# A GNN chain of four stages: the pipeline's first and last ticks ordered by graph, with lent buffers

## The chip, the cores and the metric

The kernel runs on one core of one Trainium2 chip. The metric is the time of one execution on the device in microseconds (us), taken as the median of several runs. The engines of the core work from queues of their own, in order: TensorE (PE, matrix products and transposes into PSUM banks), VectorE (DVE), ScalarE (ACT, activations and copies), GpSimd (POOL) and SyncE (SP, which issues the transfers). They wait for one another by counting semaphores.

## The reference

The input is x of 16 graphs, each with 512 nodes of 128 features, and one adjacency matrix `adj` (512 x 512) for all graphs. Four layers follow, each with a residual and a layer norm over the features:

```python
x = layernorm(x + L0(x))   # GRU, 5 steps: m = adj @ h; z, r = sigmoid(.); hv = tanh(.); h = (1-z)*h + z*hv
x = layernorm(x + L1(x))   # graph attention: h = x @ W; e = leaky(h@a_src + (h@a_dst)^T), masked by adj;
                           # softmax over rows; elu(attn @ h)
x = layernorm(x + L2(x))   # x@W0 + adj@x@W1.. + adj^2@x@W2.. + adj^3@x@W3.. (both Chebyshev stacks use adj)
x = layernorm(x + L3(x))   # e = p_i + q_j, normed over the whole 512 x 512, times adj plus adj, leaky,
                           # softmax over axis 1 (the columns); sigmoid(alpha @ x)
```

The kernel computes all of it in float32, and products of the recurrence and one product of L2 as three passes over high and low parts.

## The kernel before

The program has two parts. The **GRU part** takes 80 slots (16 graphs x 5 steps) in groups of four graphs. `slots` runs, for each slot, a list of stages with a lead in slots; an engine's list is its order of work. On PE a slot holds `messages` of the slot three ahead, `to_natural` (four transposes of the new state into `ps_t`), `z_sum`, `candidate_sum`, `candidate_part`, `state_part` and `r_sum`. In the last group's last step (`slot.final`) stages that would belong to a 17th group are left out. PSUM banks have two names: `ps_m` is banks 0 and 1, which are called `A0` and `A1` in the second part.

The **tick part** (from line 424) does L1, L2 and L3 for one graph after another as a software pipeline. `ticks(eng, order)` (L255) takes for each engine one list of (stage, lag, arguments). In tick t each stage of the list works on graph t - lag, if there is one, so the order inside a tick is the same in all 21 ticks, and the first and last ticks have holes. Up to six graphs are under way:

- lag 0 and 1: `x1_turn` (transposes), `project` (h and the two attention terms), `near_row` (one term spread over partitions), `scores` (DVE: add the mask, row maximum), `shifts`, `line_exps` (ACT: two exponentials per block, the leaky branch being the larger), `probabilities` (DVE: maximum of both, row sum), `prob_turns` (16 transposes in four blocks), `prob_cols` (ACT copies);
- lag 2: `attend`, `scaled_rows`, `elu_exp`, `elu_relu`, `elu_residual`, `moments_of(b, 1)`, `root` (POOL: power -1/2), `normalise(b, 1)`, `x2_high` (ACT) and `x2_low` (POOL);
- lag 3 and 4: `once` (adj @ x2, 12 matmuls), `x2_turn`, `weigh`, `g_rows`, `twice` (adj squared times gN), `moments_of(b, 2)`, `normalise(b, 2)`, `pair_terms`, `pair_means`, `pair_spread`, `pair_sums`, `pair_variance`, `pair_root`, `column_terms`, `pair_row`, `normed` (ACT), `edge_scores`, `leaky`, `column_shifts`, `edge_exp` (ACT), `column_inverse`, `shares`;
- lag 4 and 5: `gather`, `sigmoid`, `sigmoid_residual`, `moments_of(b, 3)`, `centres`, `normalise(b, 3)` (ACT); SP then stores the graph.

`last_group` (DVE) holds the layer norm of L0 for graphs 13 to 15, spread over the first three ticks. `adj_square` (PE, L424) computes adj squared in four column blocks of four f32 matmuls (512 columns each) in ticks 1 and 2, into banks C0 and C1, from `edge` (which holds adj until then) and `adjT`; ACT copies them to `adj2T`.

Each of these stages has one buffer or one bank, and its waits count graphs: `scores(b + 1)` overwrites `state` and reads bank A2, so `near_row(b + 1)` waits until graph b's turned probabilities are copied from A2, and `pair_means(b + 1)` waits for graph b's `sigmoid`, which reads the same bank C0. `gatN` and `x3N` have two buffers each.

Of the kernel before, what the change touches and what calls it, by code (L numbers as in the profile page):

```python
# [6 lines left out]

# [5 lines left out]
F32 = mybir.dt.float32  # L13
# [39 lines left out]
def build(nc, x_nat, x_tr, adj_nat, adj_tr, keep_pack, temp_pack, out):  # L53
# [7 lines left out]
    with ExitStack() as ctx:  # L61
# [24 lines left out]
        prob = state  # L86
# [28 lines left out]
        product = wide("product", [2, NT, D])  # L115
# [26 lines left out]
        row_max, s_max, s_leak, shift = (sb(n, [NT]) for n in ("row_max", "s_max", "s_leak", "shift"))  # L142
        bias_1, bias_s, row_sum, row_inv = (sb(n, [NT]) for n in ("bias_1", "bias_s", "row_sum", "row_inv"))
        pq_mean, pq_dev, pq_dev2 = sb("pq_mean", [2]), sb("pq_dev", [NT, 2]), sb("pq_dev2", [NT, 2])
        pq_squares, e_var, e_rstd = sb("pq_squares", [1]), sb("e_var", [1]), sb("e_rstd", [1])
        c_norm, c_one = sb("c_norm", [NT]), sb("c_one", [NT])
        col_max, col_neg, col_shift = sb("col_max", [NT]), sb("col_neg", [NT]), sb("col_shift", [NT])
        pq_cols = sb("pq_cols", [NT, 2])
        col_sum, col_inv = sb("col_sum", [NT]), sb("col_inv", [NT])
# [105 lines left out]
        def ticks(eng, order):  # L255

            def tick(t, odd):
                for stage, lag, *args in order:  # L260
                    b = t - lag
                    if 0 <= b < B:
                        turn[0] = (odd + lag) % 2
                        stage(b, *args)
            deepest = max(lag for stage, lag, *args in order)
            for t in range(B + deepest):
                tick(t, t % 2)
# [40 lines left out]
        def _(pe):  # L308
# [105 lines left out]
            def to_natural(slot):  # L414
                wait(pe, h_ready, slot.q + 1)
                wait(pe, hN_lo_ready, S + slot.q - 1)
                if not (slot.final and slot.s >= 2):
                    wait(pe, hN_hi_ready, S + slot.q - 1)
                transposes(ps_t[slot.i], hT[slot.s]).then_inc(h_turned, 1)

            slots(pe, ((messages, 3), (to_natural, 0), (z_sum, 2), (candidate_sum, 1), (candidate_part, 2),
                       (state_part, 3), (r_sum, 2)))

            def adj_square(b):  # L424

                for j in (2 * b, 2 * b + 1) if isinstance(b, int) and b < 2 else ():
                    if j == 0:
                        pe.wait_ge(adjN_loaded, 16)
                        pe.wait_ge(hN_lo_ready, SLOTS + S)
                    if j >= 2:  # L430
                        pe.wait_ge(adj2_copied, j - 1)
                    for q in range(NT):
                        last = mm((C0, C1)[j % 2][:, :], edge[:, q, j * P:(j + 1) * P], adjT[:, q, :],
                                  start=(q == 0), stop=(q == NT - 1))
                    last.then_inc(adj2_ready, 1)
# [5 lines left out]
            def x1_turn(b):  # L441
                wait(pe, x1_done, b + 2)
                wait(pe, u_copied, b - 2)
                transposes(B1, flat_(one(b))).then_inc(x1_turned, 1)

            def near_row(b):

                wait(pe, projection_copied, b + 1)
                wait(pe, probs_copied, b * NT)
                for t in range(NT):  # L450
                    last = nc.tensor.transpose(A2[:, t * P:(t + 1) * P],
                                               of_graph(gatN)[:, t, D + 1:D + 2].to_broadcast([P, P]), ident)
                last.then_inc(near_ready, 1)

            def project(b):
                wait(pe, x1_copied, b + 1)
                wait(pe, probs_copied, b * NT - 1)
                for t in range(NT):
                    psum = A1[:, t * (D + 2):(t + 1) * (D + 2)] if t < NT - 1 else B1[:, 0:D + 2]
# [3 lines left out]
            def prob_turn(j):  # L463
                for t in range(NT):
                    last = nc.tensor.transpose((A0, A2, A1, A2)[j][:, t * P:(t + 1) * P],
                                               prob[:, t, j * P:(j + 1) * P], ident)
                last.then_inc(probs_turned, 1)

            def prob_turns(b):
                wait(pe, probs_ready, b * NT + NT)  # L470
                wait(pe, rows_scaled, b)
                prob_turn(0)
                prob_turn(1)

            def prob_turn_2(b):
                wait(pe, projection_copied,
                        b + 1)
                prob_turn(2)

            def prob_turn_3(b):  # L480
                wait(pe, probs_copied, b * NT + 2)
                prob_turn(3)

            def attend(b, i):
# [3 lines left out]
                for j in range(NT):  # L488
                    last = mm(A0[:, i * D:(i + 1) * D], probT[:, j, i * P:(i + 1) * P], of_graph(gatN)[:, j, 0:D],  # L489
# [5 lines left out]
            def x2_turn(b):  # L495
                wait(pe, norm_done[1], b + 1)
                wait(pe, norm_done[2], b)
                transposes(B0, flat_(x2N)).then_inc(x2_turned, 1)

            def once(b):  # L500
# [3 lines left out]
                wait(pe, u_copied, b)  # L504
                wait(pe, projection_copied, min(b + 3, B) if isinstance(b, int) else b + 3)
                by_adj(B1[:, :], x2N_hi, x2N_lo, adjT_hi, adjT_lo).then_inc(u_ready, 1)

            def weigh(b):
# [3 lines left out]
                wait(pe, norm_done[2], b)  # L512
                for t in range(NT):
                    psum = (B2, B0)[t // 2][:, (t % 2) * 2 * D:(t % 2 + 1) * 2 * D]
                    mm(psum, x2T[:, t * P:(t + 1) * P], w_x, start=(t % 2 == 0), stop=False,
                            skip_group_check=True)
                    last = mm(psum, uT[:, t * P:(t + 1) * P], w_u, start=False, stop=True,
# [3 lines left out]
            def twice(b):  # L521
# [4 lines left out]
                for t in range(NT):  # L526
                    psum = (B2, B0)[t // 2][:, (t % 2) * 2 * D + D:(t % 2 + 1) * 2 * D]
                    for j in range(NT):
                        last = mm(psum, adj2T[:, j, t * P:(t + 1) * P], gN[:, j, :], start=False,  # L529
# [5 lines left out]
            def pair_means(b):  # L535

                wait(pe, pq_cols_ready, b + 1)
                wait(pe, tanh_ready, b)
                mm(C0[:, 0:2 * NT], mean_of[:, :], pq_cols[:, :, :].rearrange("p t k -> p (t k)"), start=True,
                   stop=True).then_inc(pair_means_ready, 1)  # L540

            def pair_row(b):
                wait(pe, pq_cols_ready, b + 1)
                wait(pe, normed_ready, b * NT)
                for t in range(NT):
                    last = nc.tensor.transpose(C1[:, t * P:(t + 1) * P],
                                               pq_cols[:, t, 0:1].to_broadcast([P, P]), ident)
                last.then_inc(p_ready, 1)

            def pair_sums(b):  # L550

                wait(pe, pair_squares_ready, b + 1)
                mm(C0[:, 2 * NT:2 * NT + 1], mean_of[:, :], pq_squares[:, :], start=True,
                   stop=True).then_inc(pair_sums_ready, 1)

            def gather(b):
                wait(pe, shares_ready, b + 1)
                for i in range(NT):
                    for j in range(NT):
                        last = mm(C0[:, i * D:(i + 1) * D], edge[:, j, i * P:(i + 1) * P], yN[:, j, :],  # L560
                                  start=(j == 0), stop=(j == NT - 1))
                last.then_inc(gathered_ready, 1)

            ticks(pe, ((twice, 4), (prob_turn_3, 2), (project, 1), (attend, 2, 0), (near_row, 1),
                   (gather, 5), (once, 3), (pair_means, 4), (x2_turn, 3), (attend, 2, 1),
                   (pair_sums, 4), (pair_row, 4), (attend, 2, 2), (attend, 2, 3),
                   (adj_square, 1), (x1_turn, 0), (weigh, 3), (prob_turns, 1), (prob_turn_2, 1)))
# [3 lines left out]
        def _(act):  # L571
# [54 lines left out]

            def adj2_rows(b):
                for j in (2 * b, 2 * b + 1) if isinstance(b, int) and b < 2 else ():
                    act.wait_ge(adj2_ready, j + 1)
                    copy(adj2T[:, j, :], (C0, C1)[j % 2][:, :]).then_inc(adj2_copied, 1)  # L630
# [545 lines left out]
```

## Time and profile before

| | us |
|---|---|
| median of 3 runs (lowest to highest) | 973.37 (971.96 to 973.77) |
| profiled execution, its own time | 972.01 |
| its span, first to last instruction | 970.2 |
| DVE busy, PE busy, ACT busy, POOL busy | 837.5, 916.7, 672.3, 95.5 |
| GRU part until PE's last state transposes | 549.1 |
| tick part from there on | 421.1 |
| last store, issue to landing (median of 16) | 2.0 |

A profile lists each instruction with start and length in us from the span's start. A row's bracket gives the idle time of its engine just before it and the instruction that ended it. The busy time of a stretch is the time in which the engine ran at least one instruction. PE's ends are modelled, and its matmuls are pipelined, so a matmul's length is longer than the step from one start to the next. PEclk is the clock that PE was granted, as a share of the full 2.4 GHz; it has two levels, 1.00 and 0.50.

### The profile page before, as it was taken

The numbers are of one execution on the slowest core, as the hardware profiler recorded it, in microseconds if no ns is written. First come the engines' busy times: TensorE is split into PE (matmuls) and PEld (weight loads), VectorE is DVE, ScalarE is ACT, GpSimd is POOL, SyncE is SP. The second block draws the span as 40 slices with busy tenths as digits, with TensorE's granted clock in tenths as the row PEclk, the third lists the DMA queues.
The fourth block names the chain that finished last, engine by engine and source line by source line (L and its number), as shares of the span: only waits on it lengthen the run. The fifth ranks groups of instructions, "written<-read, shape, count | busy, mean of one in ns | idle before, by whom it ended". The sixth has DMA issues, their size and how long they took to land.

```text
span 970.2 us, 16288 instructions
## 1 busy us (share of the span) xinstructions
PE 916.7 (94%) x5230; PEld 789.5 (81%) x5230; DVE 837.5 (86%) x2525; ACT 672.3 (69%) x1241; POOL 95.5 (10%) x100
## 2 busy tenths in 40 slices
PE   8999999999999999999999698899999999999872
PEld 6888888888888888888888458899999999998862
DVE  6888888888888888888888675999999999999873
ACT  5666666666666666666666275788888888888654
POOL 0000000000000000000000001222222222222310
PEclk9999999999999999999999699999999999999996
DMA  9000000000010000000000000000000000000000
GB/s 343 10 0 1 0 22 22 1 0 0 0 44 0 0 0 0 22 22 1 0 0 0 1 0 1 1 2 23 12 12 13 13 12 12 12 12 12 12 23 22
DMA packets 6823, 16.55 MB, mean 17 GB/s; under 512 B 752, under 2 KB 752, under 8 KB 6256
## 3 DMA queue, kind: packets, MB, share of 16 engines
q1 hardware_dynamic: 6768, 15.87, 4.5%
q8 instruction: 28, 0.46, 0.2%
q14 instruction: 27, 0.22, 0.1%
HBM read 11.67 MB, written 4.19 MB: 16 GB/s over the span
## 4 chain that ended last, share of the span: by engine, by line
PE 60%; DVE 30%; issue 5%; ACT 3%; DMA 1%; POOL 0%; POOLq 0%; SPq 0%; ACTq 0%; DVEq 0%
PE bank L323 8%; PE bank L320 8%; PE bank L321 8%; PE bank L368 6%; PE bank L370 6%; PE bank L369 6%; PE bank L328 4%; PE bank L313 4%; PE bank L315 4%; PE bank L314 4%; DVE edge L1081 3%; DVE stats L825 3%; DVE state L992 3%; DVE state L971 3%; DVE edge L1066 3%
## 5 line engine op out<-in xcount | busy, mean ns | idle before, releaser
L320 PE MATMUL bank<-adjT_hi,hN 128*128 128x512 f32 x380 | 150.9, 397 | 4.7 <-issue 4.7
L321 PE MATMUL bank<-adjT_lo,hN 128*128 128x512 f32 x380 | 149.7, 394 | 0.0
L1112 POOL TENSOR_TENSOR rstd<-var_eps,minus_half 128x4 f32<-128x4 f32 x64 | 66.0, 1032 | 756.9 <-DVE var_eps L840 735.7
L602 ACT ACTIVATE work<-bank,bias_r 128x512 f32<-128x512 f32 x80 | 55.2, 690 | 108.4 <-PE bank L370 108.4
L323 PE MATMUL bank<-adjT_hi,hN 128*128 128x512 f32 x380 | 102.5, 392 | 0.0
L320 PEld LDWEIGHTS bank<-adjT_hi,hN 128*128 128x128 f32 x380 | 72.2, 190 | 19.7 <-issue 5.1
L323 PEld LDWEIGHTS bank<-adjT_hi,hN 128*128 128x128 f32 x380 | 72.0, 190 | 15.4
L321 PEld LDWEIGHTS bank<-adjT_lo,hN 128*128 128x128 f32 x380 | 72.2, 190 | 14.7
L573 ACT ACTIVATE mT_hi<-bank 128x512 fp32r<-128x512 f32 x80 | 47.9, 599 | 51.2 <-PE bank L323 51.2
L560 PE MATMUL bank<-yN,edge 128*128 128x128 f32 x512 | 63.5, 284 | 20.5 <-ACT yN L716 20.4
L560 PEld LDWEIGHTS bank<-yN,edge 128*128 128x128 f32 x512 | 60.4, 197 | 24.2 <-ACT yN L716 24.2
L939 DVE TENSOR_TENSOR work<-work,state 128x512 f32<-128x512 f32 x80 | 55.4, 692 | 27.8 <-ACT work L611 27.8
L368 PE MATMUL bank<-mT_hi,w_hi 128*128 128x512 f32 x160 | 69.6, 435 | 0.0
L740 DVE TENSOR_TENSOR hN<-bank,hN 128x512 fp32r<-128x512 f32 x64 | 44.3, 692 | 27.7 <-ACT hN L573 27.7
L489 PE MATMUL bank<-gatN,work 128*128 128x128 f32 x512 | 65.5, 277 | 0.8 <-ACT work L573 0.8
L573 ACT ACTIVATE parts<-work 128x512 fp32r<-128x512 f32 x80 | 50.7, 633 | 20.0 <-DVE work L930 20.0
L370 PE MATMUL bank<-mT_lo,w_hi 128*128 128x512 f32 x160 | 63.1, 394 | 0.0
L369 PE MATMUL bank<-mT_hi,w_lo 128*128 128x512 f32 x160 | 62.9, 393 | 0.0
L740 DVE TENSOR_TENSOR parts<-work,parts 128x512 fp32r<-128x512 f32 x80 | 55.4, 692 | 8.6 <-ACT parts L573 0.9
L529 PE MATMUL bank<-gN,adj2T 128*128 128x128 f32 x512 | 60.0, 275 | 2.5 <-ACT gN L573 2.5
L489 PEld LDWEIGHTS bank<-gatN,work 128*128 128x128 f32 x512 | 60.7, 192 | 1.1 <-ACT work L573 1.1
L529 PEld LDWEIGHTS bank<-gN,adj2T 128*128 128x128 f32 x512 | 58.4, 192 | 3.3 <-ACT gN L573 3.3
(171 smaller groups left out, 2330.6 us busy)
## 6 DMA issues: line engine op xcount, KB each, us to landing
state<-x_tr SPq DMA_DIRECT2D x16, 256.0 KB, 2.7
out<-x_all SPq DMA_DIRECT2D x16, 256.0 KB, 2.0
x_all<-x_nat SPq DMA_DIRECT2D x3, 1024.0 KB, 13.6
x_all<-x_nat SPq DMA_DIRECT2D x4, 256.0 KB, 7.1
adjT<-adj_tr SPq DMA_DIRECT2D x4, 256.0 KB, 6.0
edge<-adj_nat SPq DMA_DIRECT2D x1, 1024.0 KB, 9.7
work<-temp_pack SPq DMA_DIRECT2D x1, 512.0 KB, 7.3
work<-temp_pack SPq DMA_DIRECT2D x1, 384.0 KB, 6.9
```

Of the source, the lines that this page charges most:

```text
L320: mm(psum, xN_hi[:, j, :], aT_hi[:, j, :], start=(j == 0), stop=False)
L321: mm(psum, xN_hi[:, j, :], aT_lo[:, j, :], start=False, stop=False)
L323: last = mm(psum, xN_lo[:, j, :], aT_hi[:, j, :], start=False, stop=(j == NT - 1))
L368: mm(psum, wt_hi, mv_hi, start=start, stop=False, skip_group_check=True)
L369: mm(psum, wt_lo, mv_hi, start=False, stop=False, skip_group_check=True)
L370: return mm(psum, wt_hi, mv_lo, start=False, stop=stop, skip_group_check=True)
L489: last = mm(A0[:, i * D:(i + 1) * D], probT[:, j, i * P:(i + 1) * P], of_graph(gatN)[:, j, 0:D], start=(j == 0), stop=(j == NT - 1))
L529: last = mm(psum, adj2T[:, j, t * P:(t + 1) * P], gN[:, j, :], start=False, stop=(j == NT - 1), skip_group_check=True)
L560: last = mm(C0[:, i * D:(i + 1) * D], edge[:, j, i * P:(i + 1) * P], yN[:, j, :], start=(j == 0), stop=(j == NT - 1))
L573: return nc.scalar.activation(dst, src, ACT.Copy)
L740: return tt(dst, whole, hi.bitcast(F32), ALU.subtract)
L1112: nc.gpsimd.tensor_tensor(rstd[i][:, :], var_eps[i][:, :], minus_half[:, :], ALU.pow).then_inc(rstd_ready[i], 1)
```

## The change

1. **Lists by graph.** `ticks` takes three lists for each engine. `opening` and `closing` name (stage, graph, arguments) one by one; `steady` is the old list with lags, for ticks 5 to 11 only. A counter skips what has been begun already, so each stage runs once for each graph and in the order of the graphs.
2. **Lent buffers.** Graph 1's L1 uses buffers and banks of later stages (`second_line`: scores in `scaled`, `yN`, `sgN`; exponentials in `product` and `work`; banks C0, B2, B0). Graph 15's L2 and L3 use those of the first stages (`last_edge`: `work`, `state`, `hN`; banks A0 to A2, and a new `spare_x4pre`). `line_held` and `edge_held` take from the waits the graph that no longer shares the buffer. Six waits are new: `x1_turn`, `project`, `x2_turn(0)`, `x2_cols(0)` and `u_cols(0)`, `pair_means(0)`.
3. **Squared adjacency.** Blocks 0 and 1 are computed in the last four GRU slots behind `r_sum`, into A0 and A1 (two, two, three and one matmul), and copied by ACT behind the last GRU stage; blocks 2 and 3 follow in the opening, both through C1.

```diff
+        STEADY, CLOSING = 5, 12
+        def ticks(eng, opening, steady, closing):
+            begun = collections.Counter()
+            def run(stage, b, args):
+                if b != begun[stage, *args]:
+                    return
+                begun[stage, *args] += 1
+                turn[0] = b % 2
+                stage(b, *args)
+            for stage, b, *args in opening:
+                run(stage, b, args)
+            for t in range(STEADY, CLOSING):
+                for stage, lag, *args in steady:
+                    if 0 <= t - lag < B:
+                        run(stage, t - lag, args)
+            for stage, b, *args in closing:
+                run(stage, b, args)
...
+        def line(b):
+            return second_line if b == 1 else usual_line
+        def edges(b):
+            return last_edge if b == B - 1 else usual_edge
+        def line_held(b):
+            return b - 1 if b in (1, 2) else b
+        def edge_held(b):
+            return 0 if b == B - 1 else b
...
+            def early_square(slot):
+                if not slot.final:
+                    return
+                if slot.s == 0:
+                    pe.wait_ge(adjN_loaded, 16)
+                    pe.wait_ge(m_lo_ready, SLOTS - 1)
+                    square_tile(0, A0, range(0, 2))
+                if slot.s == 1:
+                    square_tile(0, A0, range(2, NT))
+                if slot.s == 2:
+                    pe.wait_ge(m_lo_ready, SLOTS)
+                    square_tile(1, A1, range(0, 3))
+                if slot.s == 3:
+                    square_tile(1, A1, range(3, NT))
...
             def near_row(b):
                 wait(pe, projection_copied, b + 1)
-                wait(pe, probs_copied, b * NT)
+                wait(pe, probs_copied, line_held(b) * NT)
...
             def x2_turn(b):
                 wait(pe, norm_done[1], b + 1)
-                wait(pe, norm_done[2], b)
+                wait(pe, norm_done[2], edge_held(b))
+                if b == 0:
+                    wait(pe, probs_copied, 2 * NT)
...
+            ticks(pe, ((x1_turn, 0), (project, 0), (near_row, 0), (x1_turn, 1), (project, 1), (adj_square, 0),
+                   (near_row, 1), (adj_square, 1), (adj_square, 2), (x1_turn, 2), (adj_square, 3),
+                   (prob_turns, 0), (prob_turn_2, 0), (prob_turn_3, 0), (attend, 0, 0), (attend, 0, 1),
...
+                   (gather, 12), (once, 15), (x2_turn, 14), (pair_means, 13), (pair_row, 13),
+                   (x2_turn, 15), (pair_sums, 13), (weigh, 14), (weigh, 15), (twice, 14), (twice, 15),
+                   (gather, 13), (pair_means, 14), (pair_sums, 14), (pair_row, 14), (pair_row, 15),
+                   (pair_means, 15), (pair_sums, 15), (adj_square, 15), (gather, 14), (gather, 15)))
...
+            ticks(act, ((x1_cols, 0), (projected, 0), (x1_cols, 1), (projected, 1), (line_exps, 0, 0),
+                   (line_exps, 0, 1), (adj2_rows, 0), (line_exps, 0, 2), (line_exps, 0, 3),
+                   (line_exps, 1, 0), (line_exps, 1, 1), (prob_cols, 0, 0), (prob_cols, 0, 1),
+                   (prob_cols, 0, 2), (prob_cols, 0, 3), (line_exps, 1, 2), (line_exps, 1, 3),
...
+                   (edge_exp, 14, 3), (normalise, 13, 3), (shares, 14), (edge_exp, 15, 0),
+                   (edge_exp, 15, 1), (edge_exp, 15, 2), (edge_exp, 15, 3), (shares, 15), (adj2_rows, 14),
+                   (sigmoid, 14), (sigmoid, 15), (adj2_rows, 15), (normalise, 14, 3), (normalise, 15, 3)))
...
+            ticks(dve, ((last_group, 0, 0), (last_group, 0, 1), (scores, 0), (shifts, 0), (last_group, 0, 2),
+                   (last_group, 0, 3), (probabilities, 0, 0), (probabilities, 0, 1), (scores, 1),
+                   (shifts, 1), (probabilities, 0, 2), (probabilities, 0, 3), (last_group, 0, 4),
...
+                   (scaled_rows, 0), (elu_relu, 0), (elu_residual, 0), (moments_of, 0, 1),
+                   (normalise, 0, 1), (scores, 2), (shifts, 2), (scaled_rows, 1), (probabilities, 2, 0),
...
+                   (leaky, 15, 1), (leaky, 15, 2), (leaky, 15, 3), (column_inverse, 15),
+                   (sigmoid_residual, 14), (moments_of, 14, 3), (centres, 14, 3), (last_group, 15, 4),
+                   (last_group, 14, 6), (sigmoid_residual, 15), (moments_of, 15, 3), (last_group, 15, 6),
+                   (centres, 15, 3)))
```

## Rows read from the trace of the kernel before

**Rows 1.** The page, parts 1 and 5: busy us; mean ns of one

```profile
PE 916.7 (94%) x5230; PEld 789.5 (81%) x5230; DVE 837.5 (86%) x2525; ACT 672.3 (69%) x1241; POOL 95.5 (10%) x100
...
L1112 POOL TENSOR_TENSOR rstd<-var_eps,minus_half 128x4 f32<-128x4 f32 x64 | 66.0, 1032 | 756.9 <-DVE var_eps L840 735.7
```

**Rows 2.** Busy time by stage: window, us, busy us by engine, clock, DMA

```profile
549.10:633.35 84.25, 75.89 (x455) 62.08 (x456) 60.88 (x254) 50.30 (x98) 12.95 (x12) 0.91 0.00 1
633.35:791.52 158.17, 154.66 (x1178) 146.12 (x1177) 155.05 (x702) 139.94 (x295) 34.50 (x35) 1.00 0.04 13
791.52:970.20 178.68, 148.69 (x1094) 138.61 (x1092) 151.32 (x689) 132.82 (x285) 34.70 (x36) 0.95 0.04 14
```

**Rows 3.** Timeline of DVE: start us, us, operation, count

```profile
623.09 1.29 DVE L1081 SCALAR_TENSOR_TENSOR edge<-edge 128x512 f32<-128x512 f32 x2
...
871.56 1.29 DVE L1081 SCALAR_TENSOR_TENSOR edge<-edge 128x512 f32<-128x512 f32 x2
...
894.14 1.29 DVE L1081 SCALAR_TENSOR_TENSOR edge<-edge 128x512 f32<-128x512 f32 x2
...
951.20 1.89 DVE L1081 SCALAR_TENSOR_TENSOR edge<-edge 128x512 f32<-128x512 f32 x3
```

**Rows 4.** Waits, 543 to 630 us: in total, times, longest

```profile
DVE state L992 <- ACT work L660: 7.7, 8, 2.4
...
DVE state L971 <- PE bank L451: 6.0, 3, 3.4
```

**Rows 5.** Timeline of PE at the GRU part's end, [idle before <- releaser]

```profile
536.54 0.75 PE L328 MATMUL bank<-keep,state 128*128 128x128 f32 x4 [2.11 <-DVE state L947]
...
538.37 0.63 PE L313 MATMUL bank<-parts,u_hi 128*128 128x512 f32 x1
538.79 0.63 PE L314 MATMUL bank<-parts,u_lo 128*128 128x512 f32 x1
...
540.69 0.40 PE L368 MATMUL bank<-mT_hi,w_hi 128*128 128x512 f32 x1
540.92 0.40 PE L369 MATMUL bank<-mT_hi,w_lo 128*128 128x512 f32 x1
...
549.10 1.11 PE L328 MATMUL bank<-keep,state 128*128 128x128 f32 x4 [2.96 <-DVE state L947]
```

**Rows 6.** Busy time by stage there; the clock stands behind POOL

```profile
543.60:546.00 2.40, 2.35 (x7) 1.45 (x7) 1.99 (x5) 0.06 (x1) 0.00 (x0) 0.54 0.00 0
553.00:555.50 2.50, 1.74 (x8) 1.45 (x8) 0.00 (x0) 0.67 (x2) 0.42 (x1) 0.50 0.00 0
567.00:569.00 2.00, 2.00 (x18) 1.87 (x18) 0.53 (x6) 1.28 (x4) 1.01 (x1) 1.00 0.00 0
```

**Rows 7.** Timeline of PE, the squared adjacency's second pair of blocks

```profile
572.45 7.03 PE L433 MATMUL bank<-adjT,edge 128*128 128x512 f32 x16
```

**Rows 8.** Timeline of DVE in the first ticks

```profile
569.97 0.69 DVE L971 CUSTOM_DVE_ANT_0 state<-bank,mask 128x512 f32<-128x512 f32 x1 [2.41 <-PE bank L451]
...
603.94 0.89 DVE L825 BATCH_NORM_STATS2 stats<-bank 128x6 f32<-128x128 f32 x4 [4.48 <-PE bank L529]
...
605.40 1.11 DVE L865 TENSOR_SCALAR x2N<-x2pre,moments,rstd 128x128 f32<-128x128 f32 x4
```

**Rows 9.** Timelines of PE and of DVE at the end

```profile
938.46 3.84 PE L560 MATMUL bank<-yN,edge 128*128 128x128 f32 x32 [1.72 <-ACT yN L716]
...
955.83 5.92 PE L560 MATMUL bank<-yN,edge 128*128 128x128 f32 x32 [10.76 <-ACT yN L716]
...
962.42 0.69 DVE L1091 TENSOR_TENSOR x4pre<-sgN,work 128x512 f32<-128x512 f32 x1 [7.91 <-ACT sgN L722]
```

**Rows 10.** Timelines of POOL and of DVE, 900 to 903 us

```profile
900.83 1.27 POOL L1122 TENSOR_TENSOR hN<-x2N,hN 128x512 fp32r<-128x512 f32 x1 [0.65 <-ACT hN L573]
...
901.61 0.64 DVE L1050 CUSTOM_DVE_ANT_0 product<-work,a_i_row 128x128 f32<-128x128 f32 x1
...
902.18 0.28 DVE L1050 CUSTOM_DVE_ANT_0 product<-work,a_i_row 128x128 f32<-128x128 f32 x1
```

More of the change, by code:

```diff
@@ new lines, in build, with small @@
+        LINE_SMALL = "row_max s_max s_leak shift bias_1 bias_s row_sum row_inv"
+        EDGE_SMALL = "col_max col_neg col_shift c_norm c_one pq_mean pq_squares e_var e_rstd col_sum col_inv"
+        Line = collections.namedtuple("Line", "scores hi lo turned out mid rows " + LINE_SMALL)
+        Edge = collections.namedtuple("Edge", "x2N x2_hi x2_lo x2T uT gN low once high pairs prow edge scaled yN sgN "
+                                      "x4pre pq_cols pq_dev pq_dev2 " + EDGE_SMALL)
+        def small(names, tag, sizes={"pq_mean": 2, "pq_squares": 1, "e_var": 1, "e_rstd": 1}):
+            return {n: sb(f"{n}_{tag}", [sizes.get(n, NT)]) for n in names.split()}
@@ new lines, in rows_of, with nodes_of @@
+        def rows_of(x):
+            return x[:, :, :].rearrange("p t d -> p (t d)")
+        def nodes_of(x):
+            return x.rearrange("p (t d) -> p t d", t=NT)
+        usual_line = Line(scores=[state[:, t, :] for t in range(NT)], hi=[e_hi[:, 0], e_hi[:, 1]],
+                          lo=[e_lo[:, 0], e_lo[:, 1]], turned=[probT[:, j, :] for j in range(NT)], out=A0, mid=A1,
+                          rows=A2, **small(LINE_SMALL, "a"))
+        second_line = Line(scores=[scaled[:, 0], scaled[:, 1], rows_of(yN), rows_of(sgN)],
+                           hi=[product[:, 0], product[:, 1]], lo=[work[:, 8], work[:, 9]],
+                           turned=[x2T[:, :], uT[:, :], rows_of(gN), rows_of(x4pre)], out=C0, mid=B2, rows=B0,
+                           **small(LINE_SMALL, "b"))
@@ new lines, in build @@
+        usual_edge = Edge(x2N=x2N, x2_hi=x2N_hi, x2_lo=x2N_lo, x2T=x2T, uT=uT, gN=gN, low=B2, once=B1, high=B0,
+                          pairs=C0, prow=C1, edge=[edge[:, j, :] for j in range(NT)],
+                          scaled=[scaled[:, 0], scaled[:, 1]], yN=yN, sgN=sgN, x4pre=x4pre,
+                          pq_cols=sb("pq_cols_a", [NT, 2]), pq_dev=sb("pq_dev_a", [NT, 2]),
+                          pq_dev2=sb("pq_dev2_a", [NT, 2]), **small(EDGE_SMALL, "a"))
+        last_edge = Edge(x2N=nodes_of(work[:, 0]), x2_hi=hN[:, 1, 0], x2_lo=hN[:, 1, 1], x2T=work[:, 1],
+                         uT=work[:, 2], gN=nodes_of(work[:, 3]), low=A2, once=A1, high=A0, pairs=A1, prow=A2,
+                         edge=[state[:, j, :] for j in range(NT)], scaled=[work[:, 4], work[:, 5]],
+                         yN=nodes_of(work[:, 6]), sgN=nodes_of(work[:, 7]), x4pre=spare_x4pre,
+                         pq_cols=sb("pq_cols_b", [NT, 2]), pq_dev=sb("pq_dev_b", [NT, 2]),
+                         pq_dev2=sb("pq_dev2_b", [NT, 2]), **small(EDGE_SMALL, "b"))
@@ L269, in build, with cheb_tile @@
+        def line(b):
[6 more added lines that the diff above has]
+            return 0 if b == B - 1 else b
+        def cheb_tile(b, t):
+            own = edges(b)
+            return (own.low, own.high)[t // 2][:, (t % 2) * 2 * D + D:(t % 2 + 1) * 2 * D]
         block = ctx.enter_context(nc.Block())
@@ L636, in normalise @@
                 for t in range(NT):
-                    last = nc.scalar.activation(one(b)[:, t, :], x4pre[:, t, :], ACT.Identity,
+                    last = nc.scalar.activation(one(b)[:, t, :], edges(b).x4pre[:, t, :], ACT.Identity,
                             bias=centre[i][:, t:t + 1],
@@ L664, in prob_cols @@
                 wait(act, probs_turned, b * NT + j + 1)
-                copy(probT[:, j, :], (A0, A2, A1, A2)[j][:, :]).then_inc(probs_copied, 1)
+                own = line(b)
+                copy(own.turned[j], (own.out, own.rows, own.mid, own.rows)[j][:, :]).then_inc(probs_copied, 1)
             def elu_exp(b):
@@ L1093, in _ @@
[L1093 to L1103 removed]
+                wait(dve, norm_done[3], edge_held(b))
```

449 lines of the change are left out of this document (306 added, 143 removed).

## The prediction

> **What bounds the kernel now.** I read the summary by engine first, then the busy time by stage, then the timelines of the two ends. VectorE (DVE) and TensorE (PE) are both busy for most of the span [rows 1], but not evenly. After the GRU part come the ticks, and three stretches of them differ [rows 2]: in the middle one (ticks 5 to 11) DVE is busy 155.05 of 158.17 us, so DVE is the bound there and PE with 154.66 us is right behind; in the first (ticks 0 to 4) it is busy 60.88 of 84.25 us, in the last (ticks 12 to 20) 151.32 of 178.68 us. The same shows in one DVE mark, the middle two leaky operations of each graph [rows 3]: from graph 0 (623.09) to graph 11 (871.56) there are 11 intervals of 22.59 us; from graph 12 (894.14) to graph 15 (951.20) three of 19.0, though these ticks lack all the front stages, since no new graph enters. So at most 23.4 us of idle DVE can go in the opening and 27.4 us in the closing. Most of DVE's idle time in the opening has two causes [rows 4]: line exponentials of ScalarE (ACT), 7.7 us, and near rows of PE, 6.0 us; a third is one wait of 4.48 us for graph 0's second product [rows 8].
>
> **The GRU's last slots (square begun early).** PE waits before each of the last three state transposes, 2.11 us before the first of them and 2.96 before the last [rows 5]; behind such a wait it runs at the low one of its two levels: the granted clock is 0.54 at 543.6 to 546, still 0.50 at 553 to 555.5, and 1.00 at 567 to 569, where PE is busy without a gap [rows 6]. At the low level a 512-column matmul follows the last by 0.42 us (538.37, 538.79), at the high one by 0.23 (540.69, 540.92) [rows 5]. The edit puts eight f32 matmuls (two of four column blocks) into these gaps: two, two, three and one. One costs 7.03/8 = 0.88 us [rows 7], so two fill 1.76 us of the first wait and as much of the second, three 2.6 of 2.96, and the last one stands ahead of graph 0's first transposes. I take it that the clock then stays up, as it does at 567 with work but for short gaps. The nine low matmuls behind 536.54 then end 1.7 us sooner (9 x 0.19), the three and the transposes behind the second wait another 0.8: 2.5 us; the last matmul's 0.9 us is paid back by the faster transposes and projection behind it. Bounds: +2.5 (clock stays up) and -6 (clock stays low, a block matmul twice as long, 1.4+1.4+2.2+0.9 late). I take +2.5. The waits that this adds on PE (message halves of the last two slots, the loaded adjacency) were met over 5 us earlier; to_natural is queued behind them.
>
> The other two blocks stay in the opening; what the first pair held PE (the second took 7.03 us [rows 7]) was hidden, for PE then waited for DVE's probabilities, so nothing is gained by its leaving.
>
> **Opening.** I walked the four queues in their new order, each stage starting at the latest of its engine's last end and what it waits for. Lengths are those of the trace: 0.61 us from one 512-element DVE or ACT instruction to the next (two take 1.29 with the tail) [rows 3], 22.59 us of DVE work for a graph, and 1.03 us for a POOL root [rows 1]. In the clock of the kernel before: graph 0's near row is done at 554.1, its scores at 557.1. Graph 1 now has buffers of its own, so its scores run at 561.1 to 563.7, where before they waited for graph 0's probability banks and ran from 569.97 [rows 8]. Graph 0's last probability ends at 565.7, for graph 1's scores stand ahead of it; ACT finishes two exponentials of graph 1 before it copies the turned blocks, until 569.2; the attention takes 3.6 us, to 572.8; scaling and residual end at 575.0, moments at 576.4, the root at 577.5, the normalise at 578.6. Graph 1's normalise then ends at 593.6, where it ended at 606.5 [rows 8]; the second product of graph 0 runs 593.7 to 597.3 and the wait of 4.48 us for it falls to 0.3. The opening's DVE work ends at 621.5 instead of 633.35: 11.9 us. What stays idle in the walk: three waits for a POOL root (3.4), exponentials that ACT reaches late for graphs 1 and 2 (5.1), small ones (3.0), 11.5 of 23.4 us, which agrees. Later waits put in to protect the lent banks (graph 0's transposed x2 waits for graph 1's probabilities to be copied, 1.3 us, its copies for graph 1's attention) end before the product that weigh needs, which cost nothing; without that cover they would cost these 1.3 us. Bounds: 23.4, and below nothing by rival (d), 25 lost. Taken 11.9.
>
> **Middle.** Seven ticks keep their order and DVE stays the bound: 158.2 us, unchanged. New waits there are already met. If they cost PE its 3.5 us of slack, nothing is lost; above it, one for one.
>
> **Closing.** The same walk, from DVE's first operation of tick 12. DVE has no gap for 117 us, for front stages of graphs 12 to 15 alternate with the last layer of graphs 8 to 13: pair_terms of graphs 9 to 15 start at 26.7, 47.7, 71.6, 92.5, 115.3, 133.5 and 140.0, so graph 15, with buffers of its own, is 6.5 us behind graph 14, where the one-buffer order kept 19. PE is then the late one (two weigh stages, two second products and a gather one after the other), and DVE idles in small waits, 7.0 us in all, until its last leaky ends at 154. Then the tail. Before, the last leaky ends at 953.1, and from there to 970.2 it is 17.1 us: column sums, shares, a gather of 5.92 us at the low clock after 10.76 us idle (3.84 normally), tanh, residual after 7.91 us, moments, root, normalise, store [rows 9]. Now ACT has graph 14's shares and graph 13's normalise between, and two gathers follow one another: 17.6 us, of which 4.1 hold DVE work of graphs 14 and 15. Sum: 151.3 + 7.0 + 13.5 = 171.8, against 178.7: 6.9 us. Bounds: 13.9 with no small waits at all, and below nothing by rival (c), 3.5 lost. Taken 6.9. Stores: SP waits for the normalise of graph 14 and 15 in turn; the last lands 2.0 us after issue as before.
>
> **Sharing with POOL.** While POOL's x2_low ran from 900.83 to 902.10, a DVE multiply with two SBUF inputs took 0.64 instead of 0.28 us [rows 10]. In the middle ticks POOL's long operation falls beside scores, whose one input is PSUM, and no such stretch shows. In my walk it falls there too except for graphs 11, 14 and 15: 3 x 0.36 = 1.1 us. I take 1 us. The Trainium skill (SBUF — State Buffer, "Who interferes with whom") says that a DVE instruction with two SBUF inputs and a GpSimd instruction that reads SBUF exclude each other for the whole instruction; by it each of the nine x2_low of the two ends could block DVE for all of its 1.27 us, 11.4 us, and the rows show only the remainder of one such lock.
>
> **Sum.** 2.5 + 11.9 + 6.9 - 1.0 = 20.3 us. The profiled execution took 972.01 us (span 970.2); it would take 951.7. The median shown is 973.37, 1.36 above it. So 953.1: I say 953.
>
> **Rivals.**
> (a) Only the opening gains. For it: in the closing PE has nearly as much work as DVE, and in-order queues that share two full engines wait for each other; my walk has no jitter. Against: before, DVE idles 10 us between graphs 12 and 15 for want of front work, which is now there. 953.1 + 6.9 = 960.
> (b) The small waits go as well: the closing gains 13.9 and the opening another 3. For it: the order changes which graph fills a wait, and my stage lengths are rounded up. Against: the root waits sit in the order itself. 953.1 - 10 = 943.
> (c) POOL holds DVE up for the whole of each of the nine x2_low of the two ends, 9 x 1.27 = 11.4 us [rows 10], instead of the 1 us taken. For it: the 0.64, and that DVE now has two-input work where it idled. Against: in the walk six of the nine stand beside scores. 953.1 + 10.4 = 963.5. It is what the skill's rule above would make of it.
> (d) Slower: the low clock through the opening. Its PE work comes in bursts of under 4 us between waits, and PE was at 0.50 from 543.6 to 555.5 while fed that way [rows 6]. The opening's PE work is 50 us at the high level by my walk (75.89 busy before [rows 2], with 15 of the square, and low stretches); at the low one 100 us, which PE then needs from 547 to 647, with 11 us to DVE's end of the tick: 658 instead of 633.35, 25 us late; with the closing's 6.9, 973.4 + 25 - 6.9 = 991. Each us of work at the low level adds one us where PE is on the path, so it decides once some 20 us of the 50 run so, which uses up the sum above. Against: by the walk PE's gaps in the opening stay under 1.2 us, and at 567 the clock had come back behind such gaps.
> (e) The squares delay the GRU and nothing else changes: 953 + 8.5 = 961.5.
> (f) The change does not do what it says: a wait on a lent buffer holds graph 1 until graph 0 has freed the usual one, so the opening keeps its old pace: 953 + 11.9 = 965.
>
> **Chances.** Forecast 0.55 (948 to 957), (a) 0.14, (b) 0.10, (c) 0.05, (d) 0.06, (e) 0.03, (f) 0.04, and 0.03 for no difference, when the gains of the ends come back as longer middle ticks. The range 944 to 961 holds the forecast, (a) and part of (b). What a measurement of this kernel can tell is about 0.2%, 2 us. Slower takes (d), 0.06; the same 0.03; faster the rest, 0.91.
>
> **What would show it.** The opening from the last state update to tick 5's first product lasts 70 instead of 84 us, DVE busy over 85% of it; graph 1's scores end about 6 us before graph 0's attention; PEclk is 1.00 from 536 to 556. Middle marks stay 22.59 us apart. From tick 12's first operation to the end it is near 172 us. Wrong if the middle interval grows, if the granted clock is under 0.8 in the opening, or if DVE's waits in the closing, the tail apart, exceed 12 us.

## The result, and the profile after

The changed kernel takes 963.11 us (median of 4 runs, 961.99 to 964.18) against 973.39 for the kernel before beside it: ratio 0.9899, 95% interval 0.9885 to 0.9912. It is faster, by 1.0% or 10.3 us instead of the 20.3 that were forecast, and outside the range of 944 to 961.

First the stages, as in [rows 2] (window, us, busy us of PE, PEld, DVE, ACT, POOL, granted clock, DMA). Of the kernel after, the GRU part's end to tick 5, ticks 5 to 11, and tick 12 to the end:

```profile
548.56:622.39 73.83, 65.36 (x442) 55.03 (x443) 61.39 (x253) 50.09 (x97) 14.12 (x12) 1.00 0.00 1
622.39:780.54 158.15, 154.63 (x1181) 146.19 (x1180) 155.03 (x703) 139.90 (x295) 34.51 (x35) 1.00 0.04 13
780.54:962.30 181.76, 150.60 (x1092) 139.67 (x1090) 154.65 (x689) 132.76 (x285) 38.34 (x36) 0.92 0.04 14
```

The opening lasts 73.83 us instead of 84.25, the middle 158.15 instead of 158.17. The closing lasts 181.76 instead of 178.68: it was to lose 6.9 us and grew by 3.1, and DVE's work in it grew from 151.32 to 154.65.

The profiled execution took 964.1 us, 7.9 less than the one of before, while the medians differ by 10.3. Of the 2.4 us between the two, some 1.8 lie in the first 25 us, where PE's mean clock was lower, and the change has no part in it. Here are the windows 0 to 25 us of before, after, and the experiment e4 below, which has the change and its buffers too (the nine other executions profiled here show 0.93, like the one of after):

```profile
0.00:25.00 25.00, 20.56 (x93) 16.59 (x94) 15.14 (x49) 12.85 (x20) 0.20 (x4) 1.00 0.89 340
```
```profile
0.00:25.00 25.00, 21.38 (x85) 17.13 (x86) 14.35 (x44) 11.47 (x18) 0.20 (x4) 0.93 0.89 338
```
```profile
0.00:25.00 25.00, 21.31 (x94) 17.34 (x95) 15.28 (x49) 12.85 (x20) 0.20 (x4) 1.00 0.88 340
```

At 1.00 the first gate product of a message with the high weights starts at 16.27 (before) and 16.13 us (e4), at 0.93 at 18.03 (after). So 1.8 us of start differ between the two executions, and everything behind it is shifted; stages are compared by their lengths.

The end of the GRU part answers [rows 5]. Timeline of PE after, with the idle time and who ended it in brackets; L382 turns the state, L477 is the squared adjacency:

```profile
536.00 1.88 PE L477 MATMUL bank<-adjT,edge 128*128 128x512 f32 x4
538.27 0.66 PE L382 MATMUL bank<-keep,state 128*128 128x128 f32 x4 [0.39 <-DVE state L1128]
541.52 1.88 PE L477 MATMUL bank<-adjT,edge 128*128 128x512 f32 x4
543.79 0.66 PE L382 MATMUL bank<-keep,state 128*128 128x128 f32 x4 [0.39 <-DVE state L1128]
545.44 2.73 PE L477 MATMUL bank<-adjT,edge 128*128 128x512 f32 x6
548.56 0.66 PE L382 MATMUL bank<-keep,state 128*128 128x128 f32 x4 [0.38 <-DVE state L1128]
```

The waits of 2.1 to 3.0 us are 0.39 us now, and the clock from 536 to 556 us is 1.00. With the 1.8 us of late start taken off, the last turn comes 2.3 us sooner (549.10 before, 548.56 now).

The first ticks answer [rows 8]. Timeline of DVE after: the first score of graph 1 (written to `scaled`), the normalise of graph 0 and the first product's moments:

```profile
560.50 0.69 DVE L1152 CUSTOM_DVE_ANT_0 scaled<-bank,mask 128x512 f32<-128x512 f32 x1
...
577.58 1.12 DVE L1046 TENSOR_SCALAR x2N<-x2pre,moments,rstd 128x128 f32<-128x128 f32 x4 [1.12 <-POOL rstd L1380]
...
597.73 0.89 DVE L1005 BATCH_NORM_STATS2 stats<-bank 128x6 f32<-128x128 f32 x4 [0.34 <-PE bank L606]
```

The wait of 4.48 us is 0.34, as walked (0.3). So the opening went by the plan, and the closing did not. There the waits of DVE are, after (in total, times, longest):

```profile
DVE x4pre L1274 <- ACT sgN L852: 4.3, 1, 4.3
DVE centre L1031 <- POOL rstd L1380: 3.4, 3, 1.1
DVE col_inv_b L1269 <- ACT state L839: 2.8, 1, 2.8
DVE c_norm_a L1242 <- POOL e_rstd_a L1385: 1.7, 4, 0.7
DVE work L1046 <- POOL rstd L1380: 1.5, 2, 1.1
DVE edge L1249 <- ACT scaled L831: 1.3, 3, 0.9
DVE pq_mean_a L1215 <- PE bank L618: 1.2, 2, 0.8
...
DVE x2N L1046 <- POOL rstd L1380: 0.6, 2, 0.3
DVE e_var_a L1225 <- PE bank L632: 0.5, 1, 0.5
DVE c_norm_b L1242 <- POOL e_rstd_b L1385: 0.4, 1, 0.4
```

and before, from tick 12 on:

```profile
DVE x4pre L1091 <- ACT sgN L722: 7.9, 1, 7.9
DVE pq_mean L1032 <- PE bank L539: 2.7, 2, 1.4
DVE col_inv L1086 <- ACT edge L710: 2.4, 2, 1.2
DVE edge L1066 <- ACT scaled L703: 2.2, 4, 0.9
DVE e_var L1042 <- PE bank L553: 1.9, 3, 0.9
DVE work L865 <- POOL rstd L1112: 1.1, 1, 1.1
DVE centre L851 <- POOL rstd L1112: 1.1, 1, 1.1
```

Waits for PE's pair sums (4.6 us) did fall, to 1.7. In their place DVE waits for POOL's roots (lines with L1380 and L1385; L1112 before): 7.6 us against 2.2, and ahead of the last leaky operation 5.3 against 1.1. Four of these waits last 1.1 us each, where the operation that needs a root stands right behind the one that asks for it; before there were two.

How little there was to win is seen when the closing is cut at the end of the last leaky operation. Of before, then of after:

```profile
791.52:953.09 161.57, 142.77 (x1062) 132.88 (x1060) 148.81 (x676) 126.60 (x269) 33.70 (x35) 0.98 0.03 13
953.09:970.20 17.11, 5.92 (x32) 5.73 (x32) 2.50 (x14) 6.22 (x17) 1.01 (x1) 0.70 0.08 31
```
```profile
780.54:942.80 162.26, 140.48 (x1029) 129.74 (x1027) 149.91 (x666) 124.27 (x264) 36.33 (x34) 0.95 0.03 11
942.80:962.30 19.50, 10.13 (x64) 9.93 (x64) 4.73 (x23) 8.50 (x22) 2.02 (x2) 0.68 0.09 36
```

Before, only 161.57 - 148.81 = 12.8 of the 27.4 us of idle DVE lay ahead of the last leaky operation; 14.6 were the tail, a chain of single steps. After, the idle time there is 162.26 - 149.91 = 12.4 us: as good as nothing was filled. Nor is all of it waiting: in this stretch the view of waits lists 9.4 us before and 8.6 after, and the rest are gaps too short to be listed. The middle has such gaps too, 3.1 of its 158.15 us, though it has no listed wait at all.

### The profile page after: what moved, and what is told of

The parts are those of the page before. It is cut to its first block, busy times and chain, and to the rows that moved or that the text cites. A ratio compares the mean times of both kernels' runs of the same rounds, so it can differ in the third digit from the quotient of the medians.

```text
span 962.3 us, 16282 instructions
## 1 busy us (share of the span) xinstructions
PE 914.2 (95%) x5230; PEld 786.4 (82%) x5230; DVE 841.6 (87%) x2525; ACT 672.4 (70%) x1241; POOL 100.8 (10%) x100
## 4 chain that ended last, share of the span: by engine, by line
PE 57%; DVE 32%; issue 4%; ACT 4%; POOL 2%; DMA 1%; SPq 0%; POOLq 0%; ACTq 0%; DVEq 0%
PE bank L374 8%; PE bank L375 8%; PE bank L377 8%; PE bank L422 6%; PE bank L424 6%; PE bank L423 6%; PE bank L367 4%; PE bank L369 4%; PE bank L382 4%; PE bank L368 4%; DVE stats L1005 4%; DVE edge L1264 4%; DVE state L1152 3%; DVE state L1175 3%; DVE edge L1249 3%
## 5 line engine op out<-in xcount | busy, mean ns | idle before, releaser
L1380 POOL TENSOR_TENSOR rstd<-var_eps,minus_half 128x4 f32<-128x4 f32 x64 | 69.4, 1085 | 738.2 <-DVE var_eps L1020 700.5
L375 PEld LDWEIGHTS bank<-adjT_lo,hN 128*128 128x128 f32 x380 | 71.9, 189 | 14.6
L640 PE MATMUL bank<-yN,edge 128*128 128x128 f32 x480 | 60.2, 286 | 15.9 <-ACT yN L845 15.8
L640 PEld LDWEIGHTS bank<-yN,edge 128*128 128x128 f32 x480 | 57.5, 200 | 19.1 <-ACT yN L845 19.0
L562 PE MATMUL bank<-gatN,work 128*128 128x128 f32 x480 | 60.2, 276 | 0.7 <-ACT work L687 0.7
L711 ACT ACTIVATE work<-bank,bias_z 128x512 f32<-128x512 f32 x80 | 55.2, 690 | 6.4 <-PE bank L424 2.7
L1111 DVE SCALAR_TENSOR_TENSOR work<-work,state 128x512 f32<-128x512 f32 x80 | 55.4, 692 | 4.5 <-ACT work L716 2.1
L562 PEld LDWEIGHTS bank<-gatN,work 128*128 128x128 f32 x480 | 56.8, 192 | 1.2 <-ACT work L687 0.9
```

Source lines behind the costliest of these rows:

```text
L375: mm(psum, xN_hi[:, j, :], aT_lo[:, j, :], start=False, stop=False)
L562: last = mm(line(b).out[:, i * D:(i + 1) * D], line(b).turned[j][:, i * P:(i + 1) * P], of_graph(gatN)[:, j, 0:D], start=(j == 0), stop=(j ...
L640: last = mm(own.pairs[:, i * D:(i + 1) * D], own.edge[j][:, i * P:(i + 1) * P], own.yN[:, j, :], start=(j == 0), stop=(j == NT - 1))
L1111: stt(rh[:, slot.i], tr[:, slot.i], 1.0, hT[slot.s], ALU.add, ALU.mult).then_inc(rh_ready, 1)
L1380: nc.gpsimd.tensor_tensor(rstd[i][:, :], var_eps[i][:, :], minus_half[:, :], ALU.pow).then_inc(rstd_ready[i], 1)
```

## The experiments

Each ran in 5 rounds beside the kernel before; ratios are to that kernel.

**Which part gains, which loses.** e1 keeps opening and early squares and undoes the closing:

```
-        STEADY, CLOSING = 5, 12
+        STEADY, CLOSING = 5, 21
-            return last_edge if b == B - 1 else usual_edge
+            return usual_edge
-            return 0 if b == B - 1 else b          # edge_held
+            return b
```

> The opening and the early squares as changed; the closing undone (the steady order runs to the last tick, graph 15 in the usual buffers). Theory A, read from the two traces: the new closing is 3.1 us longer than the old one (181.8 us from tick 12's first DVE operation, against 178.7), so undoing it makes the changed kernel faster: 963.1 - 3.1 = 960.0 us. Rival B: the closing does gain the forecast 6.9 us, and the loss lies elsewhere (the first 536 us, the middle): 963.1 + 6.9 = 970.

Measured: 959.83 us, ratio 0.9868 (0.985 to 0.9887); closing 178.73 us (780.47 to 959.20). Theory A; B is out. The two ratios' intervals just touch (that of the changed kernel begins at 0.9885), and the traces have the same 3 us. e2 is the opposite: STEADY = 0, no hand-written opening, graph 1 in `usual_line`.

> The opening undone (steady order from the first tick, graph 1 in the usual buffers); the early squares and the new closing as changed. Theory A: only the GRU's end is gained (2.3 us) and the closing loses 3.1: 973.4 + 0.8 = 974.2 us. Rival B (the closing gains 6.9): 973.4 - 2.3 - 6.9 = 964.2.

Measured: 973.99 us, ratio 1.0014 (1.0004 to 1.0024): Theory A again. Its closing repeats that of the changed kernel step for step (graph 15's pair terms 146.6 us behind graph 8's in both), so it does not depend on what went before it. e10 leaves the early squares alone (STEADY = 0, CLOSING = 21, usual buffers):

> Only the early squares of the change: opening and closing undone. The forecast's term: the GRU's end gains 2.5 us and nothing behind it is lost, 973.2 - 2.5 = 970.7 us. Rival: the gain is taken back in the old opening, where PE's second square pair used to lie beside DVE's probabilities anyway: 973.

Measured: 971.91 us, ratio 0.999 (0.9976 to 1.0004), between the two and not settled by the time. The trace has the gain, the last state turn at 547.84 after a start 1.0 us late, so 2.3 us; opening (84.6 us) and middle (158.2) keep their lengths; and it shows one thing that eats most of the gain in this execution: the gather of graph 13 took 5.46 us instead of 3.84, with the clock at 0.76 on average from 918 to 925 us.

**What makes the closing long.** Three suspects were read from the trace after: POOL's x2_low, POOL's roots, and PE. For the first, timelines of POOL and of DVE beside each other, after:

```profile
873.21 1.31 POOL L1391 TENSOR_TENSOR hN<-x2N,hN 128x512 fp32r<-128x512 f32 x1
```
```profile
872.71 0.68 DVE L1175 SCALAR_TENSOR_TENSOR state<-work 128x512 f32<-128x512 f32 x1
...
873.37 1.70 DVE L1175 SCALAR_TENSOR_TENSOR state<-work 128x512 f32<-128x512 f32 x1
```

POOL's operation is the x2_low of graph 13. The DVE operation began 0.16 us into it and took 1.70 instead of 0.68 us: 0.55 us beyond POOL's end at 874.52. In the same way 1.57 instead of 0.69 beside graph 14's x2_low (892.80), 0.57 instead of 0.16 (823.30) and 0.81 instead of 0.69 (795.58): 2.4 us in all. A batch statistic, with its one input, stayed at 0.87 for four beside another x2_low (899.1), and the scores, which read one input from PSUM, stayed at 0.69 beside those of graphs 10 and 11 (794.97 and 822.57). The Trainium skill (SBUF — State Buffer, "Who interferes with whom") says just this: two SBUF inputs on DVE and a GpSimd instruction that reads SBUF exclude each other, and who comes second is shut out until the first has ended. These rows agree.

e3 makes POOL's operation short; it computes x2's low half for 4 of 128 features in graphs 9 to 15 and leaves the rest out:

```
+                n = 4 if b >= 9 else D
-                nc.gpsimd.tensor_tensor(own.x2_lo, own.x2N[:, :, :], own.x2_hi.bitcast(F32),
-                    ALU.subtract).then_inc(x2_lo_ready, 1)
+                nc.gpsimd.tensor_tensor(own.x2_lo[:, :, 0:n], own.x2N[:, :, 0:n],
+                    own.x2_hi.bitcast(F32)[:, :, 0:n], ALU.subtract).then_inc(x2_lo_ready, 1)
```

> The changed kernel, but POOL's low halves of x2 (x2_low) are computed for 4 of 128 features in graphs 9 to 15 and left stale for the others: POOL's operation of 1.27 us becomes one of well under 0.3 us. Theory Q (POOL's x2_low shuts DVE out: 1.70 instead of 0.69 us at 873.4, 1.57 at 892.8, 0.57 instead of 0.16 at 823.3, 0.81 at 795.6): DVE gets back 2.4 us and with what waits behind it 3 to 4, 963.1 -> 959.5. Theory P (PE is the late engine of the closing, busy 137 of the 143 us up to the gather of graph 13): most of the 2.4 us is hidden, 963.1 -> 962.5, or about 1 us more because the product of the low half starts a microsecond earlier.

Measured: 961.32 us, ratio 0.9882 (0.9862 to 0.9902). By the time alone that is within the uncertainty of the changed kernel's 0.9899; the trace decides. Up to the last leaky operation, e3:

```profile
780.40:940.23 159.83, 140.12 (x1029) 129.62 (x1027) 147.50 (x666) 124.18 (x264) 30.06 (x34) 0.95 0.03 12
```

DVE's busy time fell from 149.91 to 147.50, the whole 2.4 us, and the stretch by as much (162.26 to 159.83). Nothing hid it: Q for the size of the effect, but it is a quarter of what is missing.

e4 takes work from PE (`by_adj` without its `aT_lo` matmul for graphs 9 to 15):

> The changed kernel, but in graphs 9 to 15 the product of x2 with the adjacency leaves out its part with the adjacency's low half: four matmuls of 0.23 us a graph, 6.4 us of PE's work in all; no other engine's work changes. Theory P (PE is the late engine of the closing): the time falls by nearly all of it, 963.1 -> 957.5. Theory Q or a DVE bound: PE's slack hides it, 963.1 -> 962.5 or no change.

Measured: 962.1 us, ratio 0.9899 (0.9881 to 0.9918), the ratio of the changed kernel. PE lost 6 us of work and the stretch 0.4:

```profile
778.68:940.57 161.89, 134.50 (x1001) 124.48 (x999) 149.90 (x666) 124.14 (x264) 36.34 (x34) 0.95 0.03 11
```

So PE is not the late one (P falls), though it is busy 140.48 of 162.26 us there and I had named it. e5 shortens the roots: in graphs 9 to 15 it takes them for one of four node tiles and leaves the others out.

```
+                n = 1 if isinstance(b, int) and b >= 9 else NT
-                nc.gpsimd.tensor_tensor(rstd[i][:, :], var_eps[i][:, :], minus_half[:, :],
+                nc.gpsimd.tensor_tensor(rstd[i][:, 0:n], var_eps[i][:, 0:n], minus_half[:, 0:n],
                     ALU.pow).then_inc(rstd_ready[i], 1)
```

> The changed kernel, but POOL's reciprocal roots of graphs 9 to 15 are taken for one of the four node tiles (the others keep an older graph's value): about 0.53 instead of 1.02 us each. Theory W (in the new closing DVE waits mostly for a root that stands right ahead of what needs it: 5.4 of the 8.7 us of its waits up to the last leaky, and 2.2 in the tail): seven waits and two in the tail shrink by up to 0.5 us each, 963.1 -> 959.5 to 960. Rival: the waits pass to another engine's product, and only the two of the tail go, 963.1 -> 962.1.

Measured: 960.63 us, ratio 0.987 (0.9855 to 0.9884), 2.8 us less than the changed kernel by the ratios, nearer to Theory W than to its rival. Up to the last leaky operation, behind it, and graph 14's gather in PE's timeline, e5:

```profile
780.29:940.73 160.44, 140.78 (x1029) 130.08 (x1027) 149.61 (x666) 124.31 (x264) 28.44 (x34) 0.95 0.03 12
940.73:958.60 17.87, 9.15 (x64) 8.96 (x64) 4.74 (x24) 8.41 (x22) 1.08 (x2) 0.79 0.10 40
```
```profile
940.72 5.58 PE L640 MATMUL bank<-yN,edge 128*128 128x128 f32 x32 [10.88 <-ACT yN L845]
```

The idle time ahead of the last leaky operation falls by 1.5 us (160.44 - 149.61 = 10.8 instead of 12.4). The waits for roots there fall from 5.3 to 3.3 us, and 0.6 of that came back as a wait for ACT. The tail falls by 1.6, but 1.0 of it is the gather's: graph 14's took 5.58 us here and 6.58 after. So halved roots show 1.5 us ahead of the last leaky operation and some 0.6 behind it; what the other half costs was not run.

**The tail.** After, as in [rows 9], PE idles 10.88 us ahead of graph 14's gather, which then takes 6.58 us, and graph 15's follows at 3.74, behind it:

```profile
942.77 6.58 PE L640 MATMUL bank<-yN,edge 128*128 128x128 f32 x32 [10.88 <-ACT yN L845]
949.19 3.74 PE L640 MATMUL bank<-work,state 128*128 128x128 f32 x32
```

e8 fills that wait (`{14: 10}` below), e7 the same one of the old closing (e1 with `{15: 11}`):

```
                 own = edges(b)
+                for _ in range({14: 10}.get(b, 0) if isinstance(b, int) else 0):
+                    mm(B1[:, :], ident, w_cheb[:, :], start=True, stop=True)
                 wait(pe, shares_ready, b + 1)
```

> The changed kernel with 10 such matmuls ahead of the gather of graph 14 (PE stands idle 10.88 us there; the gather takes 6.58 us). Theory L: the gather of graph 14 takes 3.84 us and the next one follows at 3.74: 963.1 -> 960.8 us. Rival: the clock is low already when the fillers begin (the row ahead of them took 1.12 instead of 0.63), some run at half speed and overrun the wait: 963.1 or slower.

> The new opening with the old closing, and 11 matmuls of 512 columns (f32, 0.88 us each at the high clock, into a bank that nobody reads) on PE between the last pair sums and the last gather, where PE stands idle 10.77 us. Theory L (the last gather's 5.87 us instead of 3.84 is the low clock alone): the gather takes 3.84, 959.8 -> 957.8 us. Rival: the fillers run at the low clock themselves (1.76 us each, 19 us), and the gather is 8 us late: 968.

Measured: e8 961.48 us, ratio 0.9878 (0.9864 to 0.9892); e7 958.74 us, ratio 0.9852 (0.9836 to 0.9868). Each interval overlaps that of the same kernel without fillers (0.9885 to 0.9912, 0.985 to 0.9887), so the traces have to decide. Timelines of PE, e8 and then e7, and the tail of e8:

```profile
931.23 10.91 PE L638 MATMUL bank<-w_cheb,keep 128*128 128x512 f32 x20
942.25 3.84 PE L642 MATMUL bank<-yN,edge 128*128 128x128 f32 x32
```
```profile
933.20 11.30 PE L638 MATMUL bank<-w_cheb,keep 128*128 128x512 f32 x22
944.34 3.73 PE L642 MATMUL bank<-yN,edge 128*128 128x128 f32 x32
```
```profile
942.27:959.60 17.33, 7.66 (x64) 7.28 (x64) 4.74 (x23) 8.28 (x22) 2.02 (x2) 0.80 0.11 41
```

Both gathers run at the high level again (clock 1.00 from 940 us on): Theory L. The rival's start was there too (0.50 at 930 to 935 in e8), but the fillers ended in time. The tail of e8 lasts 17.33 us instead of 19.50. e7 is the fastest kernel here that computes all of it, and its interval lies below that of the changed kernel.

**All three costs at once, and a mixture.** e11 is e3, e5 and e8 in one:

> The changed kernel with all three suspected costs of the new closing taken away at once: x2_low for 4 of 128 features and the roots for one of four node tiles in graphs 9 to 15 (the rest stale), and 10 filling matmuls ahead of the gather of graph 14. If the three costs add up (1.8, 2.5 and 1.6 us measured one by one): 963.1 - 5.9 = 957.2 us, and the closing up to the last leaky 158 us. Rival: they hide one another (whoever waits for a root waits for the x2_low ahead of it in POOL's queue), 959 to 960.

Measured: 956.44 us, ratio 0.9835 (0.9815 to 0.9855).

```profile
780.17:938.25 158.08, 150.10 (x1049) 133.85 (x1047) 147.26 (x666) 124.14 (x264) 22.10 (x34) 0.98 0.03 12
938.25:955.10 16.85, 7.66 (x64) 7.27 (x64) 4.73 (x23) 8.28 (x22) 1.08 (x2) 0.88 0.11 42
```

The stretch lasts 158.08 us as the sum said, the closing 174.93 instead of 181.76: the three costs add up, to 6.8 us in the profiled executions and 6.2 by the ratios. e9 tried to keep the steady order up to tick 15 and the new one behind it (CLOSING = 16):

> The changed kernel, but the steady order is kept up to tick 15 (graph 15's scores) and the new closing's order is used from tick 16, so it interleaves only what is left of graphs 12 to 15. Theory A (the new closing loses where front stages are spread between the last layers, graphs 9 to 13, and wins only where graph 15 follows 14 by 6 us): the marks of graphs 9 to 12 keep 22.6 us, and graphs 13 to 15 gain: 957 to 959 us, below the 959.8 of the old closing. Rival: the waits of the last graphs are what costs and stay: 961 or more.

Measured: 969.17 us, ratio 0.9957 (0.9944 to 0.997). It answers little: at the seam DVE waits 7.16 us for a second product that the new list has PE issue late (871.22, `stats` for the product of L606), since, as I read the list, it supposes it done in another place. Here the cut between two orders made a stall of its own.

## Why the prediction was wrong

By its own steps, in lengths of the profiled executions:

- **GRU's end, +2.5:** right, 2.3. The clock stayed up, the waits were filled.
- **Opening, +11.9:** nearly right, 10.4 (84.25 to 73.83). DVE is idle 12.4 us there against 11.5 in the walk, and busy 83% of it, short of the 85%. Graph 1's first score begins at 560.50 and graph 0's scaling, which waits for its attention, at 572.72, within 1 us of the walk. With the GRU's end, e1 gives 13.1 us by the medians (972.94 - 959.83), where the forecast had 14.4. So rivals (d), (e) and (f) are out.
- **Middle, 0:** right (158.15).
- **Closing, +6.9, with 1.0 lost to POOL:** this is the step that failed; it is -3.1 (e1 against the changed kernel: 3.3 by the medians), 9 us off. The walk had 147 us of DVE work and 7.0 of small waits up to the last leaky at 154, then a tail of 17.6. Measured: 149.9 of work, 12.4 idle, leaky at 162.3, tail 19.5. The prediction's own sign of being wrong, over 12 us of waits with the tail apart, is met by the idle time, though the listed waits are 8.6 of it.
  - *The idle time, 5.3 of the 9.* "DVE has no gap for 117 us" is what failed, and with it the 7.0 us as the whole. Here are the first 117 us of the closing, the rest up to the last leaky operation, and the start of graph 13's pair terms, after:

```profile
780.54:897.54 117.00, 111.52 (x825) 102.84 (x824) 111.92 (x487) 97.51 (x204) 26.67 (x25) 1.00 0.03 9
897.54:942.80 45.26, 28.96 (x205) 26.90 (x204) 37.99 (x180) 26.76 (x60) 9.66 (x10) 0.84 0.05 17
```
```profile
901.94 0.29 DVE L1233 CUSTOM_DVE_ANT_0 product<-work,a_i_row 128x128 f32<-128x128 f32 x1
```

DVE idles 5.1 us in the 117 that were to have no gap, and 7.3 behind them, where 7.0 were foreseen. Of the 5.1, 2.6 are listed waits, 1.7 of them for roots; the other 2.5 are short gaps like those of the middle, which the sum put at nothing. Together with POOL's part they show in the walk's marks: graph 10's pair terms are 0.8 us late (48.46 us behind tick 12's first operation instead of 47.7), graph 13's 6.1 (121.40 instead of 115.3), graph 15's 6.6 (146.64 instead of 140.0).

I had set out from 27.4 us of idle DVE [rows 2] as what an order could win, with 13.9 as the upper end; one more cut of the same view shows that 12.8 us lay ahead of the last chain, and short gaps were 3.4 of these. What the new order freed in waits for PE and ACT it paid for the most part in waits for roots. e5 shows that these cost time: 1.5 us came back when the roots were halved.

  - *POOL, 1.4.* Taken at 1.0, it is 2.4 us (e3). The walk put graph 13's x2_low beside scores, and it fell on probabilities, for 1.0 us; for graph 14, where a meeting was foreseen, it took 0.9: the 0.36 of [rows 10] was the end of such a wait, not its length. For graph 11 it took 0.4, for graph 10 0.1, for graph 15 nothing. So rival (c)'s bound of 1.27 each was near for two of the nine.
  - *The tail, 1.9.* The low clock hit the first of two gathers in a row, which took 6.58 us; in the other kernels with the new closing and no fillers it took 5.58 to 6.65 behind the same wait of 10.9 us. Before, it was one gather of 5.92 [rows 9]. The prediction does not say which length it took for the two. With both at the high level the tail is 17.33 us (e8), close to the walk's 17.6.

The time came out near rival (c)'s 963.5, yet not by its way: 2.4 of its 11.4 us were there. Rival (a)'s 960 is what the change gives without its closing (e1). Its reason, two full engines that wait for each other, is not what the runs show: 6 us less work on PE took 0.4 us off the stretch (e4). What I had against it, idle DVE between graphs 12 and 15 for want of front work, held for the waits for PE's pair sums, which fell from 4.6 to 1.7 us, but waits for roots took their place. The remaining difference between e11's 174.9 us and the forecast's 171.8 I did not take apart; e11 has halved roots and not free ones, and the short gaps are in it too.

## What to carry to other kernels

Before idle time is counted as winnable, cut the stretch where the last chain begins: what lies behind that point is a chain of single steps, which the new order did not shorten here (17.11 us before, 19.50 after). Take off as well the short gaps that the busiest stretch has (3.1 us in 158 here); neither order of the closing was without them. An order that packs an engine tighter pulls each request and its use together, so count the round trips through slow helpers (a root of 1 us here) that lose their cover. Where operations of two engines shut each other out, as POOL's x2_low and DVE's operations with two SBUF inputs do here, place each long operation of the one against named operations of the other, and reckon with up to its full length where they meet (1.0 and 0.9 of 1.3 us).

## What the runs showed of the hardware

A long wait of PE cost time behind its end as well: after some 10.8 us of idle PE the gather took 5.58 to 6.65 us in every kernel here without fillers, and 3.73 and 3.84 behind matmuls that nobody reads (e7, e8). By the medians e7 won 1.1 us, which is not clear of the noise. In which wait the clock falls can differ: in e10 graph 13's gather took 5.46 us behind 1.93 us of idle PE, while in the kernel before it took 3.84 behind the same 1.93. POOL was held up as well: the root that POOL began at 924.35, while DVE added two SBUF inputs (924.18 to 924.87), took 1.39 us instead of 1.01. The start of the kernel differs by up to 1.9 us from one execution to the next with the granted clock of the first 25 us (1.00 or 0.93; 16.13 and 18.03 above), nearly as much as the measured times of the changed kernel spread (961.99 to 964.18).
